# Mixture of experts with gate and up computed transposed, weights staged by VectorE, results scaled by ScalarE

## The edit

Gate/up makes the weights stationary and streams the transposed rows, so that its result in PSUM has the hidden dimension on the partitions; the hidden transposes and their copy are gone. The stationary weights come from a double buffer `ws`, which VectorE fills from `wgu_sb` with two copies per pair, at addresses that it decodes itself. The routing weight no longer enters the hidden product: VectorE copies `meta` to `kept`, and ScalarE scales each tile's result by it, in two activations where there was one. The cast of the row numbers to `ids` moves to the next pair's turn, behind the product there.

```diff
@@ -185,14 +185,14 @@
 
         ids = [sb(f"ids{i}", [P, 2], U32) for i in range(2)]
         meta = [sb(f"meta{i}", [P, 2, 2]) for i in range(2)]
+        kept = [sb(f"kept{i}", [P, 2, 2]) for i in range(2)]
 
         xtT = [over(prod, i * 2 * DM, 2 * KC * P) for i in range(2)]
-        chT = over(prod, 4 * DM, 2 * P)
-        y_sb = [over(prod, (5 + 2 * i) * DM, 2, DM) for i in range(2)]
-        xt = [over(prod, 9 * DM + i * 2 * ROW, 2, ROW) for i in range(2)]
-        cth = [over(prod, 9 * DM + 4 * ROW + i * 2 * EI, 2, EI) for i in range(2)]
-        cgth = over(prod, 9 * DM + 4 * ROW + 4 * EI, 2, EI)
-        ch = over(prod, 9 * DM + 4 * ROW + 6 * EI, 2, EI)
+        y_sb = [over(prod, (4 + 2 * i) * DM, 2, DM) for i in range(2)]
+        xt = [over(prod, 8 * DM + i * 2 * ROW, 2, ROW) for i in range(2)]
+        cth = [over(prod, 8 * DM + 4 * ROW + i * 2 * P, 2 * P) for i in range(2)]
+        hT = [over(prod, 8 * DM + 4 * ROW + (4 + 2 * i) * P, 2 * P) for i in range(2)]
+        ws = [over(prod, 8 * DM + 4 * ROW + 8 * P + i * 2 * KC * 2 * EI, 2, KC * 2 * EI) for i in range(2)]
 
         zt = [over(wgu_sb, i * TPC * TOPK * DM, TPC * TOPK, DM).rearrange("p (t k) c -> p t k c", k=TOPK)
               for i in range(ZWAYS)]
@@ -236,6 +236,12 @@
             eng.wait_ge(S["tab_ready"], 1)
             return eng.value_load(tab[0:1, QUADS:QUADS + 1], min_val=NTOK * TOPK // P // QUAD - 2,
                                   max_val=(MAXTILES + QUAD - 1) // QUAD - 2) + 2
+
+        def quad_experts(eng, quad):
+            return eng.value_load(tab[0:1, bass.ds(quad + SLOTS, 1)], min_val=0, max_val=NE ** (QUAD + 2) - 1)
+
+        def expert(word, slot):
+            return (word // NE ** slot) % NE
 
         def fill_padding(eng, first, last, filled):
             with eng.Fori(first, last) as e:
@@ -577,19 +583,21 @@
 
             def copy_y(n, par, old):
                 act.wait_ge(S["cy_ps"], n + 1)
+                act.wait_ge(S["kept"], n + 1)
                 if old is not None:
                     act.wait_ge(y_scattered[par], old)
-                act.activation(y_sb[par][:, :, :], banks[6 + par][:, :], ACT.Copy)\
-                    .then_inc(S["cy_copied"], 1)
+                for j in range(2):
+                    last = act.activation(y_sb[par][:, j, :], banks[6 + par][:, j * DM:(j + 1) * DM], ACT.Copy,
+                                          scale=kept[par][:, j, 1:2])
+                last.then_inc(S["cy_copied"], 1)
 
             def pairs(quad, par, has_prev, has_next):
                 n = quad * 2 + par
                 if has_next:
                     copy_xT(n + 1, 1 - par)
                 act.wait_ge(S["cgu_ps"], n + 1)
-                act.activation(cth[par][:, :, :],
-                               banks[par][:, :].rearrange("p (j f) -> p j f", j=2)[:, :, 0:EI],
-                               ACT.Tanh, scale=0.5).then_inc(S["cth_ready"], 1)
+                act.activation(cth[par][:, :], banks[par][:, 0:2 * P], ACT.Tanh, scale=0.5)\
+                    .then_inc(S["cth_ready"], 1)
                 if has_prev:
 
                     first = isinstance(n, int) and n < 3
@@ -782,57 +790,40 @@
                         last = pe.transpose(banks[2][:, c:c + P], xt[par][:, j, k * P:(k + 1) * P], ident[:, :])
                 last.then_inc(S["cX_ps"], 1)
 
-            def quad_experts(quad):
-
-                return pe.value_load(tab[0:1, bass.ds(quad + SLOTS, 1)], min_val=0, max_val=NE ** (QUAD + 2) - 1)
-
-            def expert(word, slot):
-                return (word // NE ** slot) % NE
+            word = [None]
 
             def pairs(quad, par, has_prev, has_next):
                 n = quad * 2 + par
                 if has_next:
                     transposes(n + 1, 1 - par, quad if par == 0 else quad + 1)
                 if par == 0:
-                    word[0] = quad_experts(quad)
+                    word[0] = quad_experts(pe, quad)
+                pe.wait_ge(S["cX_copied"], n + 1)
+                pe.wait_ge(S["ws_ready"], n + 1)
+                if not (isinstance(n, int) and n < 2):
+                    pe.wait_ge(S["ch_ready"], n - 1)
                 for j in range(2):
-                    woff = expert(word[0], 2 * par + j) * (KC * 2 * EI)
-                    if j == 0:
-                        pe.wait_ge(S["cX_copied"], n + 1)
-                        if not (isinstance(n, int) and n < 2):
-                            pe.wait_ge(S["ch_ready"], 2 * n - 2)
-                    for k in range(KC):
-                        c = (j * KC + k) * P
-                        last = mm(banks[par][:, j * 2 * EI:(j + 1) * 2 * EI], xtT[par][:, c:c + P],
-                                  wgu_sb[:, bass.ds(woff + k * 2 * EI, 2 * EI)], k, KC)
-                    if j == 0 and has_prev:
-                        transpose_h(n - 1)
+                    for u in range(2):
+                        for k in range(KC):
+                            c = (j * KC + k) * P
+                            w = (2 * k + u) * EI
+                            last = mm(banks[par][:, (2 * u + j) * P:(2 * u + j + 1) * P],
+                                      ws[par][:, j, w:w + EI], xtT[par][:, c:c + P], k, KC)
                 last.then_inc(S["cgu_ps"], 1)
                 if has_prev:
                     down(n - 1, 1 - par, 0 if par else QUAD)
 
-            def transpose_h(n):
-                pe.wait_ge(S["ch_ready"], 2 * n + 2)
-                if not (isinstance(n, int) and n < 1):
-                    pe.wait_ge(S["chT_copied"], n)
-                for j in range(2):
-                    last = pe.transpose(banks[3][:, j * P:(j + 1) * P], ch[:, j, :], ident[:, :])
-                last.then_inc(S["chT_ps"], 1)
-
-            word = [None]
-
             def down(n, par, slot):
-                pe.wait_ge(S["chT_copied"], n + 1)
+                pe.wait_ge(S["ch_ready"], n + 1)
                 if not (isinstance(n, int) and n < 2):
                     pe.wait_ge(S["cy_copied"], n - 1)
                 for j in range(2):
-                    last = mm(banks[6 + par][:, j * DM:(j + 1) * DM], chT[:, j * P:(j + 1) * P],
+                    last = mm(banks[6 + par][:, j * DM:(j + 1) * DM], hT[par][:, j * P:(j + 1) * P],
                               wd_sb[:, bass.ds(expert(word[0], slot + j) * DM, DM)], 0, 1)
                 last.then_inc(S["cy_ps"], 1)
 
             transposes(0, 0, 0)
             quads_with_ends(pe, quads, pairs)
-            transpose_h(quads * 2 - 1)
             down(quads * 2 - 1, 1, 2)
@@ -1118,36 +1109,58 @@
 
                 dve.wait_ge(xt_loaded[par], quad * 32 + 32)
                 if not (isinstance(n, int) and n < 2):
+                    dve.wait_ge(S["kept"], n - 1)
+                dve.tensor_copy(meta[par][:, :, :], xt[par][:, :, ID:ID + 2]).then_inc(S["cmeta"], 1)
+
+            def copy_weights(n, par, quad, slot):
+                word = quad_experts(dve, quad)
+                if not (isinstance(n, int) and n < 2):
+                    dve.wait_ge(S["cgu_ps"], n - 1)
+                for j in range(2):
+                    last = dve.tensor_copy(ws[par][:, j, :],
+                                           wgu_sb[:, bass.ds(expert(word, slot + j) * (KC * 2 * EI), KC * 2 * EI)])
+                last.then_inc(S["ws_ready"], 1)
+
+            def label_rows(n, par, old):
+                if old is not None:
+                    dve.wait_ge(y_scattered[par], old)
+                dve.tensor_copy(ids[par][:, :], kept[par][:, :, 0]).then_inc(S["ids_ready"], 1)
+
+            def keep_meta(n, par):
+                dve.wait_ge(S["cmeta"], n + 1)
+                if not (isinstance(n, int) and n < 2):
                     dve.wait_ge(S["ids_ready"], n - 1)
-                dve.tensor_copy(meta[par][:, :, :], xt[par][:, :, ID:ID + 2]).then_inc(S["cmeta"], 1)
+                    dve.wait_ge(S["cy_copied"], n - 1)
+                dve.tensor_copy(kept[par][:, :, :], meta[par][:, :, :]).then_inc(S["kept"], 1)
 
             def pairs(quad, par, has_prev, has_next):
                 n = quad * 2 + par
+                if has_prev:
+                    keep_meta(n - 1, 1 - par)
                 if has_next:
                     copy_meta(n + 1, 1 - par, quad + par)
-                g_u = banks[par][:, :].rearrange("p (j f) -> p j f", j=2)
+                    copy_weights(n + 1, 1 - par, quad + par, 0 if par else 2)
                 dve.wait_ge(S["cth_ready"], n + 1)
-                dve.scalar_tensor_tensor(out=cgth[:, :, :], in0=cth[par][:, :, :], scalar=1.0,
-                                         in1=g_u[:, :, 0:EI], op0=ALU.add, op1=ALU.mult)\
+                dve.scalar_tensor_tensor(out=cth[par][:, :], in0=cth[par][:, :], scalar=1.0,
+                                         in1=banks[par][:, 0:2 * P], op0=ALU.add, op1=ALU.mult)\
                     .then_inc(S["cgth_ready"], 1)
                 dve.wait_ge(S["cgth_ready"], n + 1)
```

(27 more changed lines are left out.)

## The computation

```python
# x: 4 x 1024 tokens of 256; attention over the 16 heads of each token: QK^T, softmax and V within a token
x = layernorm(x + attention(x) @ Wfc.T)
scores = sigmoid(x @ router_weight.T)          # 32 experts, 4 groups, the best 2 groups, the best 4 experts
topk_w = 2.5 * topk_scores / topk_scores.sum()
gate_vals = silu(einsum('th,eih->tei', tokens, gate_w))     # h = 256, i = 128
up_vals = einsum('th,eih->tei', tokens, up_w)
expert_out = einsum('tei,ehi->teh', gate_vals * up_vals, down_w)
mixed = sum over the 4 picks of expert_out * topk_w
shared = (silu(t @ shared_gate.T) * (t @ shared_up.T)) @ shared_down.T
out = layernorm(x + mixed + shared)            # all in float32
```

## Baseline

| | |
|---|---|
| measured, 3 runs | 795.97 us median (790.65 to 799.58) |
| profiled execution | 798.54 us, its span 796.9 us |
| TensorE matmul / weight load busy | 609.6 us (76%) / 440.8 us (55%) |
| VectorE / ScalarE / GpSimd busy | 372.1 us (47%) / 226.7 us (28%) / 341.3 us (43%) |
| records in the whole program | 4508 matmul, 1216 VectorE, 422 ScalarE, 346 GpSimd |

### Profiler output for the unedited kernel

One profiled execution on the slowest core, in us unless ns is written; L12 is line 12 of the kernel. 1 busy time (PEld: TensorE's weight loads), 2 busy tenths in 40 slices (PEclk: granted clock), 3 DMA queues, 4 the chain that ended last, 5 costly groups with the idle time before them and its releaser, 6 DMA issues.

```text
span 796.9 us, 15309 instructions
## 1 busy us (share of the span) xinstructions
PE 609.6 (76%) x4508; PEld 440.8 (55%) x4509; DVE 372.1 (47%) x1216; ACT 226.7 (28%) x422; POOL 341.3 (43%) x346
## 2 busy tenths in 40 slices
PE   6683999596895956775761059999999999985894
PEld 2353576373745636473630047777777777764773
DVE  2341474471827547455543014444444444452574
ACT  2220315041320504030210013444333434432023
POOL 3140306446262644625445505544555555444021
PEclk9987999799898979677776569999999999998898
DMA  7957738438190877266313524444444444442996
GB/s 232 223 144 185 190 76 234 141 111 263 41 279 30 229 251 272 102 217 236 120 68 116 192 80 133 133 132 138 135 134 140 127 141 140 137 140 79 402 413 238
DMA packets 124955, 135.33 MB, mean 170 GB/s; under 512 B 77288, under 2 KB 105967, under 8 KB 124272
## 3 DMA queue, kind: packets, MB, share of 16 engines
q1 hardware_dynamic: 105424, 92.95, 40.1%
q0 software_dynamic: 13248, 35.72, 11.8%
q10 hardware_dynamic: 6240, 6.09, 2.2%
HBM read 74.79 MB, written 60.96 MB: 170 GB/s over the span
## 4 chain that ended last, share of the span: by engine, by line
PE 57%; issue 10%; another core or an unknown queue 9%; DVE 8%; DMA 7%; ACT 2%; SPq 2%; POOLq 1%; POOL 1%; ACTq 0%; DVEq 0%
PE bank L623 50%; PE bank L782 4%; DMA wgu_sb<-pick_rows 3%; PE bank L819 2%; POOL expert_rows L442 1%; DMA q_slots<-wd_sb 1%; DVE hsT L957 1%; POOLq L242 1%; DMA pick_rows<-prod,ids 1%; ACT prod L541 1%; DVE th L952 1%; DMA wqkv_sb<-in_wqkv 1%; DMA k_slots<-wd_sb 1%; DMA prod<-expert_rows 1%
## 5 line engine op out<-in xcount | busy, mean ns | idle before, releaser
L464 POOL DMA_INDIRECT pick_rows<-prod,ids x136 | 132.7, 975 | 141.4 <-ACT prod L582 88.9
L442 POOL DMA_INDIRECT expert_rows<-stage,pos x128 | 126.0, 984 | 72.1 <-issue 38.4
L623 PE MATMUL bank<-wgu_sb,prod 128*128 x544 | 144.4, 389 | 12.4 <-issue 11.3
L433 POOL TENSOR_SCALAR wgu_sb<-wgu_sb,t_mask 128x512 f32<-128x512 f32 x32 | 49.8, 1568 | 156.6 <-DVE wgu_sb L921 156.6
L623 PE MATMUL bank<-wgu_sb 128*32 128x64 f32 x2048 | 63.8, 296 | 60.3 <-DVE hsT L957 35.8
L623 PEld LDWEIGHTS bank<-wgu_sb,prod 128*128 128x128 f32 x544 | 93.7, 192 | 27.7 <-issue 20.1
L623 PEld LDWEIGHTS bank<-wgu_sb 128*32 128x32 f32 x2048 | 60.6, 139 | 67.7 <-issue 67.6
L623 PE MATMUL bank<-wd_sb,wqkv_sb 128*128 128x512 f32 x192 | 86.8, 610 | 7.4 <-DMA wqkv_sb<-in_wqkv 6.2
L782 PE MATMUL bank<-ident,prod 128*128 128x128 f32 x272 | 43.6, 284 | 44.5 <-DMA prod<-expert_rows 42.9
L623 PE MATMUL bank<-wd_sb,prod 128*128 x272 | 73.4, 392 | 0.7 <-DVE prod L1144 0.7
L1144 DVE COPY prod<-bank 128x256 f32<-128x256 f32 x68 | 28.9, 425 | 96.4 <-issue 51.3
(11 more groups left out here) (136 smaller groups left out, 796.1 us busy)
## 6 DMA issues: line engine op xcount, KB each, us to landing
prod<-expert_rows SPq DMA_DIRECT2D x136, 132.0 KB
wgu_sb<-pick_rows SPq DMA_DIRECT2D x32, 512.0 KB, 13.9
wgu_sb<-in_wgu SPq DMA_DIRECT2D x2, 2560.0 KB
wd_sb<-in_xT SPq DMA_DIRECT2D x8, 512.0 KB
q_slots<-wd_sb SPq DMA_DIRECT2D x16, 256.0 KB
k_slots<-wd_sb SPq DMA_DIRECT2D x16, 256.0 KB
wgu_sb<-q_slots SPq DMA_DIRECT2D x16, 256.0 KB
wgu_sb<-k_slots SPq DMA_DIRECT2D x64, 64.0 KB
```

The lines of the kernel that those rows point to most:

```text
L433: pool.tensor_scalar(PTx[:, hf, :, t2 * NH:(t2 + 1) * NH], PT[:, hf, :].rearrange("p (i m) -> p i m", m=NH), t2_mask[:, t2:t2 + 1], None, ...
L442: pool.indirect_dma_start(xs, bass.IndirectOffsetOnAxis(ap=pos[:, i, k:k + 1], axis=0), stage[:, i, k, :], None, bounds_check=XROWS - 1, o ...
L464: pool.indirect_dma_start(z, bass.IndirectOffsetOnAxis(ap=ids[par][:, j:j + 1], axis=0), y_sb[par][:, j, :], None, bounds_check=TOPK * NTO ...
L623: return pe.matmul(dst, lhsT, rhs, start=(k == 0), stop=(k == n - 1))
```

## Forecast, written ahead of the run

TensorE and its own sequencer were taken to bound the expert loop; 0.33 us saved a pair, less 0.05 for gate/up, gives 0.28 x 68 = 19 us, so 777 us, range 763 to 799.

## Timing with the edit

The kernel now needs 1.3% more time.

The changed kernel takes 808.37 us (median of 10 runs, 802.3 to 812.4) against 797.57 us (10 runs, 790.65 to 800.44) for the kernel before: a ratio of 1.0127, with a 95% interval of 1.0083 to 1.0172. It is slower by 1.3%. The ten runs of the changed kernel fall into two groups, four at 802.3 to 803.2 us and six at 807.4 to 812.4. The profiled execution has a span of 804.0 us.

A forecast was written before the change was run, and what follows sets the result against it.

The forecast's parts named there:

- Doubled weight loads cost TensorE almost nothing: Gate/up in the expert loop: 16 half-length records take 1.8 us a pair against 1.74, a loss of 0.05 us.
- Hidden transposes and TensorE's waits saved, 0.28 us a pair in all: Expert loop: transposes leave (about 0.23 us a pair) with part of 0.2 us idle; 0.33 saved, less 0.05.
- TensorE and its own sequencer set the pace: Expert loop: TensorE is busy 94.46 of 100 us, 3.79 us a pair; VectorE is busy 1.81, GpSimd 1.94.
- VectorE's copies as the danger: Expert loop: copies, decoding and waits fill VectorE to about 3.95 us a pair, ending near 807 us; slower by over 1%: 0.13.

The follow-up runs named there:

- run 16: Not a label of a run: the words are part of "The loop can run 16 pairs at the fast pace", where "run" is a verb.

## Looking back

### Why the prediction was wrong

**The outcome and its cause.** The prediction was 777 us, faster; measured were 808.37 us against 797.57, slower by 1.3%. The main cause is that the new expert loop collides with GpSimd's two result scatters per pair (a pair is two tiles of 128 rows, the unit in which the loop works). With one of the two scatters left out, the changed kernel took 759.12 us, 5.4% less than the kernel before (801.32 us beside it), while leaving it out of the kernel before gained only 0.8% (790.82 us against 795.19). With one scatter in both kernels the change is thus a gain of 4.7%, and with both scatters it is a loss of 1.3%.

**Doubled weight loads cost TensorE almost nothing: right, as far as TensorE's own time goes.** The prediction took 16 short records at 0.113 us each, 1.8 us a pair, from router records with the same load. In the changed kernel the 16 records take 1.88 us where they follow a pause, and 1.79 us (604.64 to 606.43) without one in the kernel with one scatter; the 8 long ones took 1.74. The Trainium skill, in "TensorE: Matmul & The Clock Gate", section "Back-to-back issue gap", says that in a sustained stream the spacing is set by the weight load and the matmul together, pipelined; its figure of about 81 ns for 128 columns is below the 112 to 113 ns of these float32 records, and the measurement decides. What the prediction left out is a cost of the short records beyond their spacing: the same cut made alone in the kernel before took it from 801.81 to 821.16 us, with both scatters in place.

**Hidden transposes and TensorE's waits saved, 0.28 us a pair in all: right in kind, and too small where nothing collides.** With one scatter a pair in both kernels, pairs went from 3.67 to 3.21 us, 0.46 us saved. With all scatters the changed kernel did run its first pairs at 3.5 us (between 485 and 530 us of the trace), 0.3 below the 3.79 of before.

**"TensorE and its own sequencer set the pace", carried over to the changed kernel: this step failed.** TensorE's busy share in the stage fell from 94% to 85%, and a pair takes 4.10 us. From about the sixteenth pair on, in nearly every even pair (the first of the two in a turn of the loop), the semaphore post that tells the other engines of TensorE's finished gate/up work comes 2.1 to 2.6 us late: tanh starts 2.4 to 2.9 us after the start of the last gate/up record and not 0.31. Tanh, the product and down all start behind it. In a pair of the trace the gate/up records were through at about 605.9 us and tanh began at 608.46, with the posts of three groups bunched at 608.44 to 608.56. The prediction's sum has no term for this: it took it, without saying so, that an engine's result is known when its last record ends. That held for every pair of the kernel before (0.42 us from the start of the last record), so nothing on its tanh line warned of it. What could have been read is that GpSimd issues its four scatters per turn with little room: each takes 0.97 us, the second follows after 0.3 us, and GpSimd is idle for 2.18 and 0.92 us in turn between two such pairs. These are its scatters in the kernel before:

```profile
603.59 0.97 POOL L464 DMA_INDIRECT pick_rows<-prod,ids  x1 [2.18 <-ACT prod L582]
604.87 0.97 POOL L464 DMA_INDIRECT pick_rows<-prod,ids  x1 [0.30 <-issue]
606.76 0.97 POOL L464 DMA_INDIRECT pick_rows<-prod,ids  x1 [0.92 <-issue]
```

That this would make posts late could not be read there.

**What makes the posts late.** The second scatter is needed: leaving it out of the changed kernel removed the lateness in all 68 pairs, with the short records in place. Short records make it worse. Cutting the old kernel's gate/up into 16 of them, with nothing else changed, brought tanh up to 1.5 us behind the last record in even pairs (0.31 is on time) and 821.16 us. Going back to 8 records of 256 columns in the changed kernel took the share of even pairs with tanh over 1.5 us behind from 77% to 13%, at 797.74 us (against 801.32 for the kernel before; a direction only, as its runs spread over 1.8%). But short records are not the whole of it: with the long ones 9 of the some 50 posts of down in the trace still came 1.1 to 1.9 us late, and none did in the kernel before. Scatters of 16 columns in place of 256, as many as before, left the lateness (808.17 us), so their number matters and not their bytes; row loads cut to half their width left it as well (814.81 us).

**VectorE's copies as the danger: wrong as the way to slower.** The prediction's rival was a VectorE filled to 3.95 us a pair, ending near 807 us. The time is close to that, the reason is not, so that agreement is luck: VectorE is busy 2.02 us a pair, a copy takes 0.43 us where 0.69 was the bound, and with the copies cut to two columns the kernel took 819.28 us, no less. The Trainium skill, in "SBUF — State Buffer", section "SBUF: two separate sides", says that such a float32 copy locks GpSimd out of a shared port while it writes scatter descriptors. The trace agrees in kind, with small numbers: 29 of the 32 scatters that start while a copy runs take 1.11 to 1.18 us, where the others take about 0.98, and 30 of the 98 copies that start while a scatter runs take over 0.5 us instead of 0.43. Without the copies every scatter takes 0.97 to 1.02 us, and the time is not better for it.

**What stays open.** How the scatters hold back TensorE's posts and SyncE's sequencer is not shown, and neither is whether it is GpSimd's issuing or the pieces that the DMA engines move. The slow instructions of SyncE's sequencer (about 0.7 us) come in the same stretches, but they are not what makes tanh late: with long records there are 71 of them, almost as many as the 76 of the changed kernel, and tanh is mostly on time. There they may be a cost of their own, as TensorE then waited 16.8 us for the row loads that SyncE issues, against 1.3 in the kernel before; that is argued and not tested. Late posts are also not the only form: with the cast of the row numbers moved back to where the kernel before has it, tanh was over 1.5 us behind in only 20% of even pairs, and the kernel still took 804.55 us, with VectorE waiting 42.7 us for scatters to land. Leaving out a scatter shortens that wait too, so how much each form costs in the changed kernel was not divided. Short records with one scatter were not tried in the old order. The changed kernel's ten runs fall into two groups, 802.3 to 803.2 and 807.4 to 812.4 us, and with one trace it is not known whether they differ in when the late rhythm sets in. Whether the lateness exists when no trace is recorded was not tried either, so that the recording itself is not excluded as a part of the cause.

### What to carry to other kernels

When the engine that sets the pace gets faster, look at what shares the loop with it, in number of operations and not only in busy share: here GpSimd was busy half the time, and leaving out one of its two scatters a pair saved 0.8% in the old order and 6.6% in the new one. A wait that ends well after the releasing engine's last record is a sign to take out one suspect in both kernels; the difference of the two differences tells what the change is worth and what the meeting costs. A change that is a loss as a whole may hold a gain that another change (here fewer scatters) would set free.

### What the runs showed of the hardware

- TensorE's semaphore posts can come 2.1 to 2.6 us after the work while it goes on through its queue; in the pair shown, three groups' posts then arrive within 0.12 us. With one scatter a pair in place of two, all 68 come on time.
- In the same stretches some instructions of SyncE's sequencer take about 0.7 us. Between 480 and 740 us there are 18 of 0.65 to 0.75 us in the kernel before, 76 in the changed kernel, 84 without the copies, 101 with narrow row loads, 95 with thin scatters, 71 with long records, 33 with the cast moved back, and 2 with one scatter a pair.
- The loop can run 16 pairs at the fast pace and then fall into a slow rhythm that repeats every turn, 8.2 to 8.3 us for two pairs (tanh at 608.46, 616.72 and 624.95 us), until the stage is nearly over.
- Float32 records with a 128x128 weight load follow each other at 0.113 us with 32 streamed columns and at 0.112 us (1.79 / 16) with 128.
